# Running sums of dt*A by bf16 products of three exact parts, and new orders of the steps

**Trace summary.** One profiled execution on the slowest core, in us unless ns is written; L12 is line 12 of the kernel. 1 busy time (PEld: TensorE's weight loads), 2 busy tenths in 40 slices (PEclk: granted clock), 3 DMA queues, 4 the chain that ended last, 5 costly groups with the idle time before them and its releaser, 6 DMA issues.

```text
span 223.6 us, 3751 instructions; the slowest of 8 cores (221.9 to 223.6 us)
## 1 busy us (share of the span) xinstructions
PE 212.9 (95%) x1143; PEld 164.6 (74%) x1143; DVE 176.6 (79%) x430; ACT 120.8 (54%) x343; POOL 70.7 (32%) x137
## 2 busy tenths in 40 slices
PE   7998999999999999999999999989999997999984
PEld 6885887676968859859768768867777774688763
DVE  6268785676999989978998889977957999757770
ACT  0067204425839497577588479476635954455421
POOL 8500031012112041131241171178089264931100
DMA  2899950101102002002010000000000000000001
GB/s 65 232 224 310 348 239 3 31 18 25 25 3 49 1 0 52 1 7 46 0 33 15 10 18 0 0 23 3 1 0 3 1 0 0 3 0 23 0 26 47
DMA packets 5762, 10.55 MB, mean 47 GB/s; under 512 B 1520, under 2 KB 4208, under 8 KB 5232
## 3 DMA queue, kind: packets, MB, share of 16 engines
q1 hardware_dynamic: 5456, 10.27, 16.2%
q10 hardware_dynamic: 288, 0.04, 0.1%
HBM read 9.79 MB, written 0.52 MB: 46 GB/s over the span
## 4 chain that ended last, share of the span: by engine, by line
PE 66%; DMA 9%; DVE 9%; POOL 4%; issue 4%; ACT 3%; SPq 3%; DVEq 0%; POOLq 0%; ACTq 0%
PE ps L1227 18%; PE ps L1210 13%; DMA wl<-in_l 9%; PE ps L1248 7%; PE ps L1175 4%; PE ps L1220 4%; DVE xbc L982 3%; PE ps L1373 3%; PE ps L1310 2%; PE ps L1359 2%; PE ps L1214 2%; PE ps L1401 2%; PE ps L1269 2%; PE ps L1393 1%; PE ps L1319 1%
## 5 line engine op out<-in xcount | busy, mean ns | idle before, releaser
L1227 PE MATMUL ps<-vo,pT 128*128 128x256 f32 (+1 forms) x200 | 46.9, 381 | 1.6 <-ACT pT L594 1.6
L1227 PEld LDWEIGHTS ps<-vo,pT 128*128 128x128 f32 (+1 forms) x200 | 36.5, 190 | 6.9 <-issue 2.8
L1210 PE MATMUL ps<-qk,xT 128*128 128x462 f32 (+1 forms) x96 | 37.1, 508 | 0.6 <-DVE qk L1027 0.6
L982 DVE SCALAR_TENSOR_TENSOR xbc<-raw,cols,xbc 128x128 f32<-128x128 f32 x132 | 36.9, 347 | 0.4
L1210 PEld LDWEIGHTS ps<-qk,xT 128*128 128x128 f32 x96 | 18.0, 190 | 13.5 <-issue 10.8
L1248 PE MATMUL ps<-hnT,w_in 128*128 128x128 f32 x180 | 23.4, 280 | 0.0
L1248 PEld LDWEIGHTS ps<-hnT,w_in 128*128 128x128 f32 x180 | 21.3, 192 | 2.3 <-issue 2.0
L824 DVE TENSOR_REDUCE mx<-ps 128x6 f32<-128x462 f32 (+1 forms) x32 | 17.7, 553 | 3.7 <-PE ps L1214 3.2
L594 ACT COPY pT<-ps 128x512 f32<-128x512 f32 (+1 forms) x28 | 12.9, 492 | 14.1 <-PE ps L1220 14.1
L703 ACT ACTIVATE xbc<-raw,cols 128x128 f32<-128x128 f32 x44 | 18.7, 484 | 0.5
L588 ACT ACTIVATE sc<-sc 128x462 f32<-128x462 f32 (+1 forms) x24 | 12.5, 546 | 7.6 <-DVE sc L830 7.5
(11 more groups left out here) (174 smaller groups left out, 439.6 us busy)
## 6 DMA issues: line engine op xcount, KB each, us to landing
w_in<-in_in_proj SPq DMA_DIRECT2D x1, 1288.0 KB, 22.9
wk<-in_Wk SPq DMA_DIRECT2D x4, 256.0 KB, 7.1
wqT<-in_WqT SPq DMA_DIRECT2D x2, 512.0 KB, 10.5
xT<-in_xT SPq DMA_DIRECT2D x8, 128.0 KB, 2.0
wv<-in_Wv SPq DMA_DIRECT2D x1, 1024.0 KB, 15.6
wo<-in_Wo SPq DMA_DIRECT2D x1, 1024.0 KB, 18.7
wl<-in_l SPq DMA_DIRECT2D x1, 1024.0 KB, 20.4
xb<-in_x SPq DMA_DIRECT2D x8, 128.0 KB, 2.6
```

Source lines behind the costliest of these rows:

```text
L982: dve.scalar_tensor_tensor(x, raw[:, j, k - 1:k - 1 + P], cw[:, j, k - 1:k], x, ALU.mult, ALU.add).then_inc(done, 1)
L1210: pe.matmul(ps[g][:, 0:w], xT[:, k, :], qk0[:, k, h0 * SK:h0 * SK + w], start=(k == 0), stop=False)
L1227: m = pe.matmul(acc, pT[0:rows, k, :], vo[0:rows, k * D:(k + 1) * D], start=(k == 0), stop=(k == len(kts) - 1))
```

**Old kernel.**

| what | value |
|---|---|
| time, median of 3 | 225.34 us (225.28 to 225.44) |
| the profiled execution's own time | 225.4 us |
| its span, slowest core (all cores) | 223.6 us (221.9 to 223.6) |
| TensorE matmul busy | 212.9 us, 95% |
| TensorE weight loads busy | 164.6 us, 74% |
| VectorE busy | 176.6 us, 79% |
| ScalarE busy | 120.8 us, 54% |
| GpSimd busy | 70.7 us, 32% |
| granted TensorE clock, all cores | 1.00 |

**Reference program.**

```python
dt = jax.nn.softplus(zxbcdt[..., -H_M:] + dt_bias)      # 8 heads
...
A = -jnp.exp(A_log)
decay = jnp.exp(dt * A)
dbx = dt[..., None] * xh
def step(h, inp):
    dec, u, bt, ct = inp
    h = h * dec[:, :, None, None] + u[..., None] * bt[:, None, None, :]
    y = jnp.einsum('bhpn,bn->bhp', h, ct)
    return (h, y)
```

**Change tried.** The sums of dt*A are no longer two f32 products. dt*A is cut into three parts that bf16 holds exactly: `top` reads the upper 16 bits of an f32 number as a bf16 number; VectorE takes the whole less its top, and that less its own top, into the new tile `rest_a`. The triangles are made in bf16 beside the f32 ones, which stay for their other uses, and each sum is three bf16 products added in PSUM. TensorE waits for a new semaphore, `a_rest`. The lists of steps of GpSimd, ScalarE, VectorE and TensorE change in `middle` and `last_steps`, and three waits are added on TensorE (in `scores0` and `project_dt` on `dt_step`, in `project_out` on `xnT_ready`).

```diff
+        upto_b, after_b = sb("upto_b", [P, P], BF16), sb("after_b", [P, P], BF16)
+        rest_a = sb("rest_a", [P, 2, 2, HM])
...
+        def top(x):
+
+            return x.bitcast(BF16).rearrange("p (h two) -> p h two", two=2)[:, :, 1]
...
+            pool.memset(upto_b[:, :], 1.0)
+            pool.memset(after_b[:, :], 1.0)
...
+            pool.affine_select(out=upto_b[:, :], in_=upto_b[:, :], compare_op=ALU.is_ge, fill=0.0, base=0,
+                               pattern=[[1, P]], channel_multiplier=-1)
+            pool.affine_select(out=after_b[:, :], in_=after_b[:, :], compare_op=ALU.is_gt, fill=0.0, base=0,
...
             def dt_decay(t):
                 dve.wait_ge(dt_ready, t + 1)
                 dve.tensor_tensor(dt_a[:, t % 2, 1, :], dt_a[:, t % 2, 0, :], a_neg, ALU.mult).then_inc(a_ready, 1)
+                whole, middle, low = dt_a[:, t % 2, 1, :], rest_a[:, t % 2, 0, :], rest_a[:, t % 2, 1, :]
+                dve.wait_ge(a_ready, t + 1)
+                dve.tensor_tensor(middle, whole, top(whole), ALU.subtract).then_inc(a_rest, 1)
+                dve.wait_ge(a_rest, 2 * t + 1)
+                dve.tensor_tensor(low, middle, top(middle), ALU.subtract).then_inc(a_rest, 1)
...
-            middle = [(s0_shift_first, 0), (s0_shift_rest, 0), (next_state, 4), (conv_out, 3), (dt_in, 2),
-                      (s0_sums, 0), (dt_poly, 2), (s0_norm, 0), (conv_x_first, 2), (conv_x_rest, 2), (y0_add, 1),
-                      (dt_sum, 2), (y0_scale, 1), (conv_bc, 2), (y0_norm, 1), (dt_decay, 2)]
+            middle = [(s0_shift_first, 0), (s0_shift_rest, 0), (next_state, 4), (conv_out, 3), (s0_sums, 0),
+                      (s0_norm, 0), (dt_in, 2), (conv_x_first, 2), (conv_x_rest, 2), (y0_add, 1), (dt_poly, 2),
+                      (y0_scale, 1), (dt_sum, 2), (conv_bc, 2), (y0_norm, 1), (dt_decay, 2)]
...
-                [(s0_shift_first, 0),],
-                [(s0_shift_rest, 1), (conv_out, 4), (next_state, 5), (s0_sums, 1), (dt_in, 3), (dt_poly, 3),
-                 (conv_bc, 3), (dt_sum, 3), (conv_x_first, 3), (conv_x_rest, 3), (s0_norm, 1), (y0_add, 2),
-                 (y0_scale, 2), (y0_norm, 2), (dt_decay, 3), (conv_out, 3), (s0_shift_first, 0), (gate_in, 3),
-                 (s0_shift_rest, 0), (next_state, 4), (s0_sums, 0), (s0_norm, 0), (dt_in, 2), (conv_bc, 2),
-                 (bound_state, 3), (conv_x_first, 2), (gate_in, 2), (conv_x_rest, 2), (dt_poly, 2), (y0_add, 1),
-                 (dt_sum, 2), (y0_scale, 1), (causal, 3), (dt_decay, 2), (from_state, 3), (y0_norm, 1), (mix, 3),
-                 (gate, 3), (next_state, 3)],
-                [(dt_in, 2), (conv_out, 3), (dt_poly, 2), (conv_bc, 2), (conv_x_first, 2), (conv_x_rest, 2),
-                 (dt_sum, 2), (gate_in, 2), (y0_add, 1), (y0_scale, 1), (causal, 3), (x2_add, 4), (y0_norm, 1),
-                 (mix, 3), (from_state, 3), (dt_decay, 2), (xn_norm, 4)],
-                [(gate, 4), (next_state, 4), (dt_in, 2), (conv_out, 3), (conv_bc, 2), (conv_x_first, 2),
-                 (dt_poly, 2), (gate_in, 2), (dt_sum, 2), (s1_shift, 5), (causal, 3), (s1_sums, 5), (conv_x_rest, 2),
-                 (dt_decay, 2), (mix, 3), (x2_add, 4), (conv_out, 2), (s1_norm, 5), (from_state, 3), (xn_norm, 4),
-                 (next_state, 3)],
-                [(gate, 4), (causal, 3), (from_state, 3), (mix, 3), (gate, 3), (x2_add, 4), (s1_shift, 5)],
-                [(xn_norm, 5), (s1_sums, 6), (s1_norm, 6), (out_add, 7), (x2_add, 4), (xn_norm, 4), (s1_shift, 5),
-                 (s1_sums, 5), (s1_norm, 5), (out_add, 6), (s1_shift, 4), (s1_sums, 4), (s1_norm, 4)],
-                [(out_add, 6), (out_add, 5)]]
+                [(s0_shift_first, 0), (s0_shift_rest, 0)],
+                [(next_state, 5), (conv_out, 4), (dt_in, 3), (s0_sums, 1), (conv_bc, 3), (conv_x_first, 3),
+                 (conv_x_rest, 3), (s0_norm, 1), (dt_poly, 3), (y0_add, 2), (conv_out, 3), (dt_sum, 3),
+                 (dt_decay, 3), (y0_scale, 2), (gate_in, 3), (y0_norm, 2), (s0_shift_first, 0), (s0_shift_rest, 0),
+                 (next_state, 4), (s0_sums, 0), (conv_bc, 2), (s0_norm, 0), (conv_x_first, 2), (dt_in, 2),
+                 (gate_in, 2), (dt_poly, 2), (conv_x_rest, 2), (dt_sum, 2), (y0_add, 1), (bound_state, 3),
+                 (y0_scale, 1), (dt_decay, 2), (causal, 3), (y0_norm, 1), (mix, 3), (from_state, 3), (gate, 3),
+                 (next_state, 3), (dt_in, 1), (dt_poly, 1), (conv_out, 2), (conv_bc, 1)],
+                [(conv_x_first, 2), (conv_x_rest, 2), (y0_add, 1), (dt_sum, 2), (gate_in, 2), (y0_scale, 1),
+                 (x2_add, 4), (y0_norm, 1), (dt_decay, 2), (from_state, 3), (causal, 3), (xn_norm, 4), (mix, 3),
+                 (next_state, 3), (gate, 3)],
...
+                    if g == 2 and t > 2:
+                        pe.wait_ge(dt_step, 2 * t - 5)
...
+                if t:
+                    pe.wait_ge(dt_step, 2 * t - 1)
...
             def decays(t):
 
-                dt_a_t = dt_a[:, t % 2, 1, :]
+                parts = [dt_a[:, t % 2, 1, :], rest_a[:, t % 2, 0, :], rest_a[:, t % 2, 1, :]]
                 pe.wait_ge(a_ready, t + 1)
+                pe.wait_ge(a_rest, 2 * t + 2)
                 pe.wait_ge(xbc_ready, full(t + 1) and t + 1)
                 pe.wait_ge(dt_step, 2 * upto(t + 2))
                 pe.wait_ge(cs_exp, t)
@@ -1330,8 +1353,11 @@
                 pe.wait_ge(y_sum, full(t))
                 if t >= PRE:
                     pe.matmul(g_ps, xbc[:, t % 3, JB, :], xbc[:, t % 3, JC, :], start=True, stop=True)
-                pe.matmul(cs_ps[:, 0:HM], tri[:, :], dt_a_t, start=True, stop=True)
-                pe.matmul(cs_ps[:, HM:], after[:, :], dt_a_t, start=True, stop=True).then_inc(cs_done, 1)
+                for k, part in enumerate(parts):
+                    pe.matmul(cs_ps[:, 0:HM], upto_b[:, :], top(part), start=(k == 0), stop=(k == 2))
+                for k, part in enumerate(parts):
+                    m = pe.matmul(cs_ps[:, HM:], after_b[:, :], top(part), start=(k == 0), stop=(k == 2))
+                m.then_inc(cs_done, 1)
...
+                pe.wait_ge(xnT_ready, min(full(t), 2))
...
-            middle = [(late_fill_second, 0), (late_fill_first, 0), (scores0, 0), (turn_hn, 2), (add_state, 4),
-                      (turn_probs0, 1), (project_bc, 2), (project_dt, 2), (project_in, 2), (attend0, 1), (decays, 3),
-                      (turn_x, 3), (turn_b, 3)]
+            middle = [(late_fill_first, 0), (late_fill_second, 0), (scores0, 0), (turn_hn, 2), (add_state, 4),
+                      (turn_probs0, 1), (project_bc, 2), (project_in, 2), (project_dt, 2), (attend0, 1), (turn_b, 3),
+                      (decays, 3), (turn_x, 3)]
             run_steps(MIDDLE, middle, whole_only, carried_only)
             last_steps = [
-                [(late_fill_first, 0),],
-                [(scores0, 1), (turn_hn, 3), (add_state, 5), (turn_probs0, 2), (project_dt, 3), (project_bc, 3),
-                 (project_in, 3), (decays, 4), (attend0, 2), (turn_x, 4), (turn_b, 4), (scores0, 0),
-                 (turn_probs0, 1), (turn_hn, 2), (add_state, 4), (project_bc, 2), (project_dt, 2), (project_in, 2),
-                 (attend0, 1), (turn_x, 3), (decays, 3), (inherit, 3), (turn_b, 3), (decays_between, 3),
-                 (turn_probs0, 0), (mix, 3), (turn_hn, 1), (add_state, 3), (project_bc, 1), (project_dt, 1),
-                 (turn_u, 3), (project_in, 1), (turn_x, 2)],
-                [(decays, 3), (attend0, 1), (project_out, 4), (decays_between, 3), (inherit, 3)],
-                [(turn_b, 4),],
-                [(mix, 5), (turn_hn, 3), (turn_xn, 6), (add_state, 5), (project_bc, 3), (project_dt, 3), (turn_u, 5),
-                 (project_in, 3), (turn_x, 4), (scores1, 6), (decays, 4), (project_out, 5), (decays_between, 4),
-                 (turn_b, 4), (inherit, 4), (add_state, 4), (mix, 4), (turn_probs1, 6), (inherit, 3), (turn_x, 3)],
-                [(decays, 4), (decays_between, 4), (turn_xn, 6), (turn_u, 5), (mix, 4), (project_out, 5),
-                 (scores1, 6), (turn_u, 4), (attend1, 7), (turn_xn, 5), (project_out, 4), (turn_probs1, 6),
+                [(late_fill_first, 0), (scores0, 0)],
+                [(add_state, 5), (turn_hn, 3), (turn_probs0, 2), (project_dt, 3), (project_bc, 3)],
+                [(project_in, 4), (attend0, 3), (turn_b, 5), (turn_x, 5)],
+                [(decays, 6), (scores0, 2), (turn_probs0, 3), (turn_hn, 4), (add_state, 6), (project_bc, 4),
+                 (project_dt, 4), (project_in, 4), (turn_x, 5), (attend0, 3), (decays, 5), (decays_between, 5),
+                 (turn_b, 5), (turn_probs0, 2), (inherit, 5), (mix, 5), (turn_hn, 3), (add_state, 5),
+                 (project_bc, 3), (project_dt, 3), (turn_u, 5), (project_in, 3), (turn_x, 4), (turn_b, 4),
+                 (attend0, 2), (project_out, 5), (inherit, 4), (decays, 4), (decays_between, 4), (mix, 4),
```

(56 more changed lines are left out.)

**Predicted.** The prediction took TensorE to bound the kernel where the change acts. It summed -0.9 us (TensorE), +0.3 (VectorE) and -0.2 (new orders) to -0.8 us, giving 224.5 us, range 223.2 to 226.0.

**Outcome.** New time over old: 1.0374, so slower.

| | before | changed |
|---|---|---|
| time, median of 4 | 225.32 us (225.28 to 225.44) | 233.75 us (232.60 to 235.05) |
| the profiled execution's own time | 225.4 us | 234.78 us |
| spans of the cores | 221.9 to 223.6 us | 227.7 to 232.5 us |
| mean granted TensorE clock of the cores | 1.00 | 0.949 to 0.978 |

The changed kernel is slower: ratio 1.0374, 95% interval 1.0303 to 1.0446. What is new in the table is the clock. All 32 cores of its four launches fell somewhere: their means are 0.949 to 0.992. In the profile of the kernel before no core fell. The ratios leave out launches in which one die ran longer than the other at a lower clock, or which took over 1.5% more than their kernel's fastest, but all four launches of the changed kernel are in its 1.0374, though each has cores at 0.949 to 0.958.

The account below looks back on a forecast made before the run.

Parts of the forecast that it names:

- TensorE bounds the kernel, and the waits begin only at the end: TensorE busy all 40.00 us between 100 and 140 us, VectorE 36.34; TensorE begins to wait from 180 us on.
- What TensorE saves: Sums of dt*A: six bf16 products at 0.33 us replace an f32 pair at 0.44, saving 0.9 us in eight tiles.
- The prediction's other case: On TensorE, bf16 products at half the estimated pitch would save 0.28 us a tile, 2.2 us in all.
- What VectorE pays: Two subtractions cost 0.32 us a tile, 2.6 in all, mostly hidden; 0.3 us may be added in the last tile.
- The lists gain 0.2 us: New orders of all engines, mostly in the last iterations where TensorE idles 1.7 + 0.8 us, gain 0.2 us, wide error.
- The rival of 226.3 us: VectorE, 91% busy, falls 2.6 us behind; TensorE waits at turns and in last iterations: 226.3 us; chance of slower 0.24.

Follow-up runs that it names:

- the arithmetic alone: Changed kernel with the four engines' old `middle` and `last_steps` lists, keeping bf16 products, subtractions and three new waits; 231.53 to 236.38 us in five launches.
- the lists alone: Changed kernel with the old two f32 products, without subtractions or bf16 triangles, keeping new lists and waits; ratio 1.0173 (229.01 and 229.75 us).
- the other four kernels: Changed kernel with tile 5's wait filled (1.0281), both waits filled (1.0150), or mix first on VectorE (1.0130); kernel before with a longer tile 5 wait (1.0096).

**Why the prediction was wrong.**

It said 224.5 us, 0.8 less than before; the kernel took 233.75 us, 8.4 more. The main cause is TensorE's clock, which the prediction's sum held at full speed without a reason. TensorE stands idle longer at two places where it waits for a VectorE product that its own next step needs, called mix (1.22 instead of 0.41 us at 167 us, up to 3.4 instead of 0.95 us at 185 us), and behind such a wait its granted clock falls to half for about 3 to 7 us; on a part of the cores a stretch at 0.81 of 40 to 50 us follows. With VectorE left as late as it was, and both waits filled by 3.4 us of idle products, no core of the profiled launch fell there, the cores that kept their clock had a median span of 224.5 us instead of 225.8 to 232.8, and the launch in which all kept it took 227.7 us. So about 2 of the 8.4 us are there without any fall; the rest comes with the clock.

Point by point.

- **TensorE bounds the kernel, and the waits begin only at the end.** Right for 100 to 140 us, where it is busy for 40.00 of 40 us before and after. Wrong as a bound for what follows: from 150 us on, single waits for VectorE decide, and the prediction looked at their sum in a stretch of 20 us, not at their length.
- **What TensorE saves.** Right in sign, its size put at half. The f32 pair was read as 0.44 us a tile from its weight loads in the last tile; where TensorE is full the pair holds it for 0.36 us. A bf16 product was put at 0.055 us, half the pitch of an f32 record; it holds the engine for 0.025 us, and six for 0.15 us instead of 0.33. That is 0.21 us a tile and 1.7 us in eight, not 0.11 and 0.9; the stretch from one tile's sums to the next in the full stage, 16.53 us before and 16.33 us changed, says the same. The prediction's other case, 0.28 us a tile, had the bf16 products right and the f32 pair too long. The Trainium skill, page "TensorE: Matmul & The Clock Gate", in "Weight-path perf modes", says that loads of 128 bf16 columns take a fast path that f32 loads don't, and in Part 1 that starts never come closer than about 25 ns. The trace agrees with the second number, 0.025 us; which part of the gain the faster loads make, no run here tells apart.
- **What VectorE pays.** Failed. It was put at 0.32 us a tile, hidden but for 0.3 us at the end. The subtractions take 0.17 us each where GpSimd is quiet, but one of the two takes 0.90 to 1.13 us where it meets GpSimd's product of 128x512 in tile 6 at full clock, and then ends with it. They stand ahead of the product that TensorE waits for. At full clock the stretch from the start of TensorE's mix products of tile 4 to those of tile 6 takes 38.0 us before, 40.2 with the arithmetic alone, 39.5 with the lists alone and 40.9 with both and the first wait filled: 2.9 us, about what the two waits grew by (0.8 and 2.3 us). Faster work ahead of them gave back about 0.9 us (the mix of tile 4 starts at a median of 147.6 instead of 148.6 us over the eight cores).
- **The lists gain 0.2 us.** Failed. The old arithmetic with the new lists took 229.0 to 229.8 us, 1.7% more than before. In tile 6 they put a step of 0.6 us ahead of mix on VectorE that stood behind it.
- **The rival of 226.3 us.** It named the right place, VectorE late and TensorE waiting, and without the clock it would have been nearer: the best launch with both waits filled took 227.7 us.
- **What was left out.** The sum held the clock at the 1.00 of the page before. In the changed kernel's profile the falls give 1.6 us (mix of tile 4 to tile 6: 42.5 against 40.9 us at full clock) and 2.6 us (mix 6 to mix 7: 10.0 against 7.4) on a core that falls twice; a core at 0.81 loses 4.8 us in its last 28 us alone (33.2 against 28.4). Part 1 of that page of the Trainium skill has the rule: a TensorE that idles is throttled to 1.2 GHz, and when it strikes depends on a hardware monitor that runs free of the kernel. The traces agree: with one schedule and one wait of 1.20 us put into the kernel before, 7 of 32 cores fell and 25 did not.

How the losses of span add up. Core 4, which had no 0.81, loses 4.5 us (223.2 to 227.7): it gains 2.0 up to the mix of tile 4, loses 4.5 to that of tile 6 (waits 2.9, fall 1.6) and 2.0 to that of tile 7 (fall 2.6, less 0.6 that the kernel gains there without one), and nothing behind it. Core 0, the slowest, loses 8.9 us: 0.1 to the mix of tile 4, 4.1 to that of tile 6, -0.1 to that of tile 7, and 4.8 at 0.81 to the end. In its 4.1 us the two waits grew by only 1.2 us (1.22 and 1.3 instead of 0.41 and 0.95), as the slowed TensorE comes later to the second; the rest is the slower clock.

What stays open: why 0.81 comes. By mean clocks of 0.96 or less, it showed in all four launches of the changed kernel, in four of five with the arithmetic alone and in two of four with the lists alone, and in none of the sixteen launches of the other four kernels, of which four had a wait of 1.20 us in that place. But it is not the change's alone: the kernel before, too, had cores at 0.94 in 4 of the 15 launches beside the experiments, and those took 234.7 to 235.3 us. The same page of the Trainium skill tells in Part 1 of a peak-current limit at 13/16 of the clock that holds a whole die once three of its cores run dense matmuls. The number is the trace's 0.81, and in the profile all four cores of die 0 had it; but in another launch only cores 0 and 1 of that die had means of 0.949 and 0.958 while 2 and 3 kept 0.976 and 0.978, so here it did not always hold a die. A core's own return from half clock is not needed: core 2 of the changed kernel went from 1.00 to 0.81 at about 177 us without having been at half, behind the same wait of 1.2 us as its neighbours. What sets it off was not tried.

**What to carry to other kernels.**

Where an engine is full for most of the span, look up each of its single waits, not only their sum: a wait that grows by 0.8 us cost 0.5 us where the clock held and about 2 us more where it fell, and with eight cores the slowest decides. When a change shortens the bound engine's work and lengthens that of the one that it waits for, find the product that is waited for, count what stands ahead of it in the other engine's list (here 1.9 us where there had been 0.1), and see whether GpSimd runs a large elementwise product at that moment. If a wait can't be removed, idle products in it can hold the clock: here they took the kernel from a ratio of 1.037 to 1.015.

**What the hardware showed that was not expected.**

- Two f32 products of 8 columns with 128x128 weights hold TensorE for 0.36 us in the full pipeline, six bf16 ones for 0.15 us, 0.025 us each.
- A 128x8 subtraction on VectorE took 1.00 us instead of 0.17 beside a GpSimd product of 1.04 us, and ended with it.
- The fall of the clock is a matter of chance for a core (in launches without a trace it is read from the core's mean clock): behind a wait of 1.20 us (kernel before, lengthened) 7 of 32 cores fell; with one of 3.2 us at 185 us, the first filled, 23 of 32; with 1.2 and up to 3.4 us, 32 of 32.
- It can also happen early: in the kernel with both waits filled, a core that had 1.01 us of work between 26 and 28 us, behind a wait for weights, ran at 0.5 until about 35 us.
